# Masked attention with residual and layer norm: adjacency loads move from ScalarE's queue to SP's, and the moves are shared out anew

**Profiler page.** One profiled execution on the slowest core, in us unless ns is written; L12 is line 12 of the kernel. 1 busy time (PEld: TensorE's weight loads), 2 busy tenths in 40 slices (PEclk: granted clock), 3 DMA queues, 4 the chain that ended last, 5 costly groups with the idle time before them and its releaser, 6 DMA issues. The chain is left out here.

```text
span 982.3 us, 12481 instructions
## 1 busy us (share of the span) xinstructions
PE 934.7 (95%) x4104; PEld 767.1 (78%) x4104; DVE 769.3 (78%) x910; ACT 758.6 (77%) x786; POOL 601.6 (61%) x771
## 2 busy tenths in 40 slices
PE   7879999999999999999999999999999999999986
PEld 4658887887878887878787878887878887888875
DVE  4867877888778888777888878877777878788794
ACT  4868778787878787878787878787878787878882
POOL 0255756666657666657575656665666666656585
PEclk9989999999999999999999999999999999999999
DMA  9997788788878887878788888887888787878742
GB/s 364 321 247 234 226 223 255 222 262 224 248 228 255 235 263 220 258 216 259 226 251 233 253 226 259 226 266 221 252 228 253 222 262 224 258 224 256 221 102 51
DMA packets 104192, 232.71 MB, mean 237 GB/s; under 512 B 15040, under 2 KB 79040, under 8 KB 104128
## 3 DMA queue, kind: packets, MB, share of 16 engines
q10 hardware_dynamic: 25632, 140.00, 45.0%
q1 hardware_dynamic: 78496, 91.93, 35.5%
HBM read 163.64 MB, written 3.15 MB: 170 GB/s over the span
## 5 line engine op out<-in xcount | busy, mean ns | idle before, releaser
L528 POOL COPY cols_of<-ring 32x768 f32<-32x768 f32 x667 | 551.9, 827 | 333.2 <-DVE ring L413 290.1
L293 PE MATMUL sum_ps<-cols_of,values_sb 128*128 128x256 f32 x2304 | 592.4, 382 | 31.8 <-DMA cols_of<-ring 26.5
L293 PEld LDWEIGHTS sum_ps<-cols_of,values_sb 128*128 128x128 f32 x2304 | 429.8, 189 | 132.2 <-DMA cols_of<-ring 48.3
L345 ACT ACTIVATE ring<-ring,exp_bias 128x1536 f32<-128x1536 f32 x192 | 303.0, 1578 | 184.7 <-DMA cols_of<-ring 106.3
L413 DVE STREAM_TRANSPOSE ring<-ring 128x1536 f32<-128x1536 f32 x192 | 341.1, 1777 | 103.2 <-ACT ring L345 102.4
L398 DVE CUSTOM_DVE_ANT_0 ring<-score_ps,ring 128x1536 f32<-128x1536 f32 x192 | 336.5, 1753 | 82.2 <-PE score_ps L274 81.9
L272 PE MATMUL score_ps<-keys_hi,query_hi 128*128 128x512 f32 x576 | 329.3, 572 | 3.9 <-DVE unit_max L398 3.9
L338 ACT ACTIVATE ring<-ring 128x1536 f32<-128x1536 int32 x192 | 282.2, 1471 | 2.2 <-DMA ring<-adj_dram 2.2
L274 PE MATMUL score_ps<-keys_hi,query_lo 128*128 128x512 f32 x576 | 228.1, 396 | 0.0
L273 PE MATMUL score_ps<-keys_lo,query_hi 128*128 128x512 f32 x576 | 226.8, 394 | 0.0
L354 ACT ACTIVATE cols_of<-ring 32x768 f32<-32x768 f32 x197 | 165.9, 842 | 6.5 <-DVE ring L413 3.1
(11 more groups left out here) (23 smaller groups left out, 106.7 us busy)
## 6 DMA issues: line engine op xcount, KB each, us to landing
ring<-adj_dram ACTq DMA_DIRECT2D x178, 768.0 KB, 6.4
cols_of<-ring SPq DMA_DIRECT2D x662, 96.0 KB, 6.1
ring<-adj_dram SPq DMA_DIRECT2D x7, 1536.0 KB, 15.3
ring<-inputs_t_dram SPq DMA_DIRECT2D x4, 768.0 KB, 11.8
xt_sb<-x_t_dram SPq DMA_DIRECT2D x24, 128.0 KB, 5.6
values_sb<-values_dram SPq DMA_DIRECT2D x16, 192.0 KB, 8.7
x_sb<-x_dram SPq DMA_DIRECT2D x24, 128.0 KB, 5.9
out_dram<-out_sb SPq DMA_DIRECT2D x24, 128.0 KB, 5.6
```

The source lines that it names most:

```text
L293: last = pe.matmul(sum_ps[p % 2][:, 0, :], values_sb[:, k % CHUNKS, b, :], probs, start=q == 0 and b == 0, stop=q == STEPS - 1 and b == BL ...
L345: nc.scalar.activation(unit(g), unit(g), ACT.Exp, bias=exp_bias[:, p % 3, t : t + 1], scale=SCALE, accum_out=unit_sum[:, p % 3, t, c : c + ...
L528: last = nc.gpsimd.tensor_copy(turned(k, a, c), quadrant(k, a, c))
```

**Timings so far.**

- timed runs, median: 990.11 us
- the profiled execution: 984.14 us, span 982.3 us
- PE busy: 934.7 us (95%)
- DVE, ACT, POOL busy: 769.3, 758.6, 601.6 us
- DMA queue of the adjacency loads on ACT (q10): 140.00 MB, 45.0% of 16 engines
- DMA queue of SP, with the moves (q1): 91.93 MB, 35.5%
- cols_of moves by DMA: 662 of 96 KB, 6.1 us from issue to landing
- adjacency loads by ACT: 178 of 768 KB, 6.4 us

**Reference program.**

```python
anchor_adj = einsum('md,de,ne->mn', x, weight, input)
scores = where(adj > 0, anchor_adj, -2**32 + 1)
atten = softmax(scores / 0.07, axis=1)
out = layernorm(x + atten @ input)      # eps 1e-5, over the last axis
```

**Patch.** SP, not ACT, issues the adjacency loads of chunks 7 and up, each after SP's moves of the chunk that follows the one whose slot is refilled. Masks on ACT run 8 units ahead of the exponential, not 9. DVE transposes unit g before it masks the scores of unit g+8, not after. POOL moves eight quadrants a chunk, not seven, and DMA six, not seven (HELPED chunks keep their counts: six POOL, three ACT, two DVE, five DMA, with other quadrants). The loads of the values go from SP's queue to POOL's, behind the landing of adjacency chunk 2; on SP, chunk 4 then follows the second x_t load directly.

```diff
-    MASK_LEAD = 9
-    POOL_MOVES = ((0, 0), (1, 1), (2, 2), (3, 3), (0, 1), (1, 2), (2, 3))
+    POOL_MOVES = ((0, 0), (1, 1), (2, 2), (3, 3), (0, 1), (1, 2), (2, 3), (3, 0))
     ACT_MOVES = ((1, 0), (3, 2))
-    DMA_MOVES = ((0, 2), (2, 0), (1, 3), (3, 1), (0, 3), (2, 1), (3, 0))
+    DMA_MOVES = ((0, 2), (2, 0), (1, 3), (3, 1), (0, 3), (2, 1))
...
@@ SP
+            def load_adj(k):
+                j = k - SLOTS
+                sp.wait_ge(moved[j % TURNED], moves_landed(j))
+                sp.wait_ge(act_moved, j + 1)
+                sp.wait_ge(pool_moved, j + 1)
+                if j in HELPED:
+                    sp.wait_ge(dve_moved, HELPED.index(j) + 1)
+                for t in range(2):
+                    sp.dma_start(ring[:, k % SLOTS, t, :],
+                                 adj_chunk(k)[:, t, :]).then_inc(adj_landed[k % SLOTS][t], 16)
...
-            load_values(0)
-            load_first_adj(4)
+            for k in range(4, SLOTS - 2):
+                load_first_adj(k)
             for k in (SLOTS - 2, SLOTS - 1):
                 sp.wait_ge(keys_made, KEYS // 2 * (k - SLOTS + 3))
                 load_first_adj(k)
-            for i in range(1, CHUNKS):
-                load_values(i)
...
                 move(k)
+                if 0 <= k - 1 and k - 1 + SLOTS < ALL_CHUNKS:
+                    load_adj(k - 1 + SLOTS)
@@ ACT
-            for g in range(MASK_LEAD):
+            for g in range(UNITS):
                 mask(g)
...
                 exp(g)
-                if g + MASK_LEAD < ALL_UNITS:
-                    mask(g + MASK_LEAD)
+                if g + UNITS < ALL_UNITS:
+                    mask(g + UNITS)
                 if g % 2 == 0 and g:
                     move(g // 2 - 1)
-                if g % 2 and 0 <= g // 2 - 1 < ALL_CHUNKS - SLOTS:
-                    load_adj(g // 2 - 1 + SLOTS)
@@ DVE
-                if g + UNITS < ALL_UNITS:
-                    mask_scores(g + UNITS)
-                    if g % UNITS == UNITS - 1:
-                        bias(g // UNITS + 1)
                 if p >= 0 and u == 0:
                     copy_sum(p)
                 turn_blocks(g)
                 if g % 2 and g // 2 in HELPED:
                     move(g // 2)
+                if g + UNITS < ALL_UNITS:
+                    mask_scores(g + UNITS)
+                    if g % UNITS == UNITS - 1:
+                        bias(g // UNITS + 1)
@@ POOL
             make_query(1)
+            pool.wait_ge(first_adj_landed[2], 16)
+            for i in range(CHUNKS):
+                load_values(i)
             for k in range(ALL_CHUNKS):
                 move(k)
```

More of the change, by code:

```diff
@@ L64, in by_act @@
     def by_act(k):
-        return ACT_MOVES + DMA_MOVES[6:] if k in HELPED else ACT_MOVES
+        return ACT_MOVES + POOL_MOVES[6:7] if k in HELPED else ACT_MOVES
     def by_dve(k):
-        return POOL_MOVES[6:] + DMA_MOVES[5:6] if k in HELPED else ()
+        return POOL_MOVES[7:] + DMA_MOVES[5:] if k in HELPED else ()
     def by_dma(k):
@@ L516, in make_query, with load_values @@
                                         ALU.subtract).then_inc(query_ready, 1)
+            def load_values(i):
+                by_part = values.rearrange("(i c b l) n -> c l i b n", c=4, b=BLOCKS, l=Q)
+                for c in range(4):
+                    nc.gpsimd.dma_start(values_sb[c * Q : (c + 1) * Q, i, :, :],
+                                        by_part[c][:, i, :, :]).then_inc(values_landed[i], 16)
             def move(k):
```

**Effect.** The kernel now needs 3.9% less time.

The changed kernel takes 950.61 us (949.50 to 951.05) against 990.01 us before: ratio 0.9606, 95% interval 0.9586 to 0.9625. The profiled execution took 951.05 us, its span is 949.2 us.

A forecast was written before the change was run, and what follows sets the result against it. The prediction took the kernel as bound by TensorE, but not wholly, with some 20 us of waits for moves the most to gain in the steady part. 990.1 - 14 (steady part) - 3 (start) = 973 us, range 962 to 988.

The forecast's parts named there:

- this wait: On ACT: waits for DMA moves before it issues adjacency loads; 78.3 us idle for moves over 600 us before its exponentials.
- The bound from PE's busy time: Mid-run PE idles about 7.5 us in 300; waits for moves scale to some 20 us, the steady part's most.
- 14 of the 20 us: Steady part, 120 to 935 us: the change was estimated to remove 14 of some 20 us of waits.
- Moves that land sooner: On SP: loads go behind moves, so moves run first; 6.47 us beside a load, 2.14 without one.
- Masks 8 units ahead and turns first: On ACT and DVE: exponent bias delayed about a turn once in eight units, which ACT's freed time should hold.
- Six DMA moves instead of seven: Per chunk: one DMA move fewer; POOL's eighth copy costs 824 ns and fits its 3.4 us idle.
- The start: Start of run: about 3 us gained from one mask fewer and the fourth adjacency chunk ahead of the values; unsure.
- The forecast way to the slow side: SP's adjacency loads hold up moves and land late, values delay POOL's first copies: near 1005 us; slower given 0.14.

**Why the direction was right and the size was not.**

**The main cause, shown.** Before, ACT stood in its own stream at a wait for DMA moves that had not landed, because it issues the load that refills a ring slot one unit too early; its next exponentials, and so the turns, moves and sums behind them, came late. The prediction named this wait, and that is why its direction was right. Issued one unit later by the same ACT on the same queue, with masks 8 units ahead and DVE turning first, the kernel took 949.86 us against 986.36 before, the whole gain of the change. The longest wait of ACT's exponentials, first before and then in that kernel (us in total, times, longest):

```profile
ACT ring L345 <- DMA cols_of<-ring: 106.3, 56, 3.3
```

```profile
ACT ring L345 <- DVE exp_bias L408: 146.9, 24, 6.6
```

The wait for moves is gone from the list. The changed kernel, with SP as the issuer, took 950.61. With the load issued at its old place on ACT and everything else changed, it took 964.47 us, no better than the new shares of the moves by themselves (962.39). So with the new shares the lead and the order earn nothing while the load is issued there; with the old shares these two were not run without the later load, and what they would earn by themselves stays open.

The total of the wait is not the loss: with the new shares alone it stayed at 108.1 us, and yet the kernel took 26 us less. What counts is how long the round takes that passes through the wait, against PE's own time for the same work. A round of the chain of the kernel before (its longest pieces: start us, length us, what ran):

```profile
840.04 1.67 ACT ring L345 x2
841.74 1.79 DVE ring L413
845.45 0.61 SPq L203
846.74 0.80 SPq L203
847.57 5.96 DMA cols_of<-ring
854.54 1.38 issue
856.11 1.38 ACT ring L338
857.51 0.85 ACT cols_of L354
858.37 0.85 ACT cols_of L354
859.24 1.67 ACT ring L345 x2
```

From exponential to exponential it takes 19.20 us (859.24 - 840.04) and covers two chunks; the fourteen rounds from 584.80 to 859.24 us take 19.0 to 20.6, 19.6 on average. PE needs less, as the chain of the kernel after shows:

```profile
300.20 0.86 PE sum_ps L297 x4
...
315.76 0.86 PE sum_ps L297 x4
```

Ten steps in 15.56 us, so 18.7 us for the twelve steps of two chunks. Before, PE waited for a round that it could outrun.

**The bound from PE's busy time: this step failed.** The prediction took PE's idle time, 7.5 us in each 300, as all that could be had, 20 us over the run. But over the whole span PE's idle time fell by only 18.9 us (982.3 - 934.7 before, 949.2 - 920.5 after), while the span fell by 33.1: the other 14.2 us had stood in PE's busy time. The profile has a better meter, the weight loads, which take 189 ns each before and after. Their waits over the run, before and then after:

```profile
PEld sum_ps L293 <- DMA cols_of<-ring: 48.3, 53, 7.3
PE sum_ps L293 <- DMA cols_of<-ring: 26.5, 32, 6.9
```

```profile
PEld sum_ps L297 <- DMA cols_of<-ring: 6.2, 1, 6.2
PE sum_ps L297 <- DMA cols_of<-ring: 5.8, 1, 5.8
```

For the weight loads the wait shrank by 42.1 us, for the matmuls by 20.7. The count of matmuls says the same: 2598 in 600 us before and 2717 after makes 35.7 us over the 815 us from 120 to 935 (815 x 119 / 2717). The row of the weight loads was there to read before, and so were the rounds of 19.6 us in the chain and PE's own step, where PE runs without a wait near the end:

```profile
894.89 0.86 PE sum_ps L293 x4
...
910.46 0.86 PE sum_ps L293 x4
```

That is ten steps in 15.57 us, as after. Either row pointed to some 40 us (48.3 less the 7.3 of the first sum; or about 0.9 us in each of the some 42 rounds that 815 us hold), near 950 us, and the measured 950.61 lies below the range that was given. The Trainium skill, "Perfetto Trace Analysis", section "Identifying the Most-Contended Engine", says that TensorE's matmul busy share is not a good measure of how close a kernel is to the chip's limit and that the share of peak arithmetic and the busy share of the weight loads are to be used instead. This trace agrees: between 300 and 600 us matmul busy time rose 2.5% (292.55 to 300.00 us), weight-load busy time 5.4% (241.50 to 254.62), and matmuls done 4.7% (1298 to 1359).

**14 of the 20 us: too cautious too.** The prediction let 6 of those 20 us of waits stay and gave no row for it. None stayed in the middle of the run: PE is busy 300.00 of 300 us.

**Moves that land sooner: true, and not the cause.** Moves fell from 6.1 to 2.2 us to landing once the loads came behind them on one queue, and the prediction leaned on that. With the loads on ACT's queue but issued later (masks 8 units ahead, turns first), moves took 5.4 us and the kernel still took 949.86 us; with the loads alone on SP they took 2.2 us, and the kernel 964.94. The Trainium skill, "Trainium Kernel Development and Optimization", section "Key Constraints", says that DMAs issued from several engines run on the same 16 DMA engines and interleave. That agrees with the 5.4 us beside a load and 2.2 us ahead of one, and here it did not set the time.

**Masks 8 units ahead and turns first: not side costs, but conditions.** The prediction booked both as a small delay of the exponent bias. ACT does wait for the bias now (151.7 us, 3.0 before), and it costs PE nothing in the middle of the run. What the prediction missed is that the loads on SP need both. With the loads alone on SP the kernel took 964.94 us, since masks 9 units ahead waited 162.5 us for loads to land. With masks at 8 but DVE's old order it took 978.73, since each turn stood behind a mask not yet made (DVE waited 179.6 us for them). With turns first but masks at 9 it took 972.58, and masks waited 154.3 us for loads. All three together took 950.97.

**Six DMA moves instead of seven: right by itself, nothing in company.** Alone, on the kernel before, the new shares gave 962.39 us: the round before held seven SP issues of about 0.6 us, and one fewer shortens it. The traces bear this out: nine such rounds that stand whole in that kernel's chain take 18.6 to 19.4 us, 18.9 on average, 0.7 less than before, and between them the chain runs through PE. That leaves 0.2 us above PE's 18.7, where 0.9 stood before. In the changed kernel, the old shares cost about 1 us (951.60). So some 963 to 965 us could be reached in two ways, by the shares or by the loads on SP. The two were not run together without the rest; their gains, 26 and 22 us, cannot add in full, since PE has nothing left to give below some 950 us.

**The start: no gain where 3 us was forecast.** The prediction expected it from one mask fewer and an earlier adjacency chunk, and called the term unsure. In the first 120 us PE did 409 matmuls before and 403 after; at 4.53 a microsecond (2717 in 600 us) that is 1.3 us lost, but over all the kernels run the count goes from 400 to 410, so a loss is not shown either. Issuing the values took POOL 10.0 us (16 of 630 ns).

**The forecast way to the slow side did not come.** The prediction feared that loads in one queue with the moves would hold these up, and land late. The loads in SP's queue did not hold up the moves (2.2 us to landing), and after the change ACT waited only 6.3 us for loads in the whole run.

**What to carry to other kernels.**

A wait that an engine meets in its own stream before it issues a DMA delays all of its later arithmetic, as ACT's did here; move the issue to the place where its inputs have landed, on the same engine or on an idle one, and then check that whoever reads the load is as far behind it as the load takes. Loads, mask lead and the order on the next engine were one change: the loads with only one of the other two gave 9 to 14 us, the loads by themselves 22, all three 35. Read how much TensorE can still give from the count of matmuls or the weight loads in a stretch and from the length of the repeating round in the chain, not from the matmuls' busy share.

**What the runs showed that was not expected.**

- Putting the loads on another queue was worth nothing in time here, although it changed the moves from 5.4 to 2.5 us to landing (949.86 and 950.97 us with the same order of work).
- Shortening the mask lead by one unit made a kernel 14 us slower (964.94 to 978.73), and 22 us faster (972.58 to 950.97) when DVE turned first.
- DVE's last normalisation, the same 48 instructions, took 689 ns each before and 362 after (31.1 and 15.4 us in all). It follows the order on DVE: 362 to 385 ns in all six kernels that turn first, 602 to 722 in all five that mask first. Why the order changes it is not shown.
